# Attention and expert kernel: side work of TensorE in pieces over the slots, first stacks filled another way

**Profile.** The page is one execution under the profiler, slowest core; times in us unless marked ns, Lnnn a source line. Parts: engine busy times, 40 slices in busy tenths (PEclk is TensorE's granted clock), DMA queues, the critical chain, the costliest instruction groups (busy, mean ns, idle before and its releaser), DMA issues. The chain is left out here.

```text
span 1360.5 us, 21962 instructions
## 1 busy us (share of the span) xinstructions
PE 1252.7 (92%) x5564; PEld 689.3 (51%) x5565; DVE 686.2 (50%) x1178; ACT 523.7 (38%) x992; POOL 696.4 (51%) x602
## 2 busy tenths in 40 slices
PE   4999999999999999999932599999999999989998
PEld 2444454444544544544312344444444444479997
DVE  3677666676666667666349322222222222226666
ACT  1365555555555655555610122222222222212221
POOL 1387777687787777777835422222222222035443
PEclk7699899899999999999965699999999999989999
DMA  6555635445645544544045142222222222248787
GB/s 179 144 142 149 165 116 149 123 125 142 164 120 145 155 117 125 157 133 111 17 182 205 39 124 87 87 89 93 93 93 93 86 86 90 69 161 286 265 280 229
DMA packets 93921, 184.06 MB, mean 135 GB/s; under 512 B 11408, under 2 KB 13968, under 8 KB 93888
## 3 DMA queue, kind: packets, MB, share of 16 engines
q1 hardware_dynamic: 83008, 148.00, 37.3%
q0 software_dynamic: 10880, 35.66, 8.4%
HBM read 130.60 MB, written 52.49 MB: 135 GB/s over the span
## 5 line engine op out<-in xcount | busy, mean ns | idle before, releaser
L664 DVE TENSOR_REDUCE row_max<-bank 128x1 f32<-128x512 f32 x512 | 335.9, 686 | 154.9 <-PE bank L498 148.6
L608 ACT ACTIVATE probsT<-bank 128x512 f32<-128x512 f32 x512 | 291.9, 597 | 243.0 <-PE bank L510 227.5
L387 POOL TENSOR_TENSOR key_sum<-key_sum,probsT 128x1024 f32<-128x1024 f32 x128 | 301.9, 2371 | 40.2 <-ACT probsT L608 40.2
L498 PE MATMUL bank<-k_stack,q_stack 96*128 96x512 f32 x512 | 270.0, 531 | 15.1 <-DVE row_max L664 12.3
L1192 PE MATMUL bank<-gate_up_sb,rows_T 128*128 x576 | 273.7, 598 | 1.6 <-ACT rows_T L1127 1.6
L383 POOL TENSOR_TENSOR key_sum<-probsT 128x1024 f32<-128x1024 f32 x64 | 151.6, 2378 | 123.2 <-ACT probsT L608 122.3
L510 PE MATMUL bank<-q_stack,k_stack 99*128 99x512 f32 x512 | 211.9, 415 | 0.9 <-ACT probsT L608 0.9
L498 PEld LDWEIGHTS bank<-k_stack,q_stack 96*128 96x128 f32 x512 | 102.2, 200 | 199.5 <-DVE row_max L664 128.9
L1192 PEld LDWEIGHTS bank<-gate_up_sb,rows_T 128*128 128x128 f32 x576 | 104.8, 192 | 106.7 <-issue 106.7
L520 PE MATMUL bank<-probsT,vals 128*32 128x512 f32 x1024 | 146.1, 644 | 0.7 <-ACT probsT L608 0.7
L1078 POOL COPY row_prob<-slot_prob 128x1 f32 (+1 forms) x72 | 13.2, 183 | 258.7 <-DVE rows_scaled L1093 255.6
(11 more groups left out here) (141 smaller groups left out, 1512.7 us busy)
## 6 DMA issues: line engine op xcount, KB each, us to landing
expert_rows_dram<-rows_out SPq DMA_DIRECT2D x72, 256.0 KB, 2.1
k_stack<-hi_dram SPq DMA_DIRECT2D x64, 256.0 KB, 4.0
q_stack<-hi_dram SPq DMA_DIRECT2D x64, 256.0 KB, 6.7
x_row<-in_x SPq DMA_DIRECT2D x16, 512.0 KB, 3.7
hi_dram<-q_hi SPq DMA_DIRECT2D x32, 256.0 KB, 2.0
lo_dram<-q_lo SPq DMA_DIRECT2D x32, 256.0 KB, 2.0
k_stack<-lo_dram SPq DMA_DIRECT2D x32, 256.0 KB, 4.9
q_stack<-lo_dram SPq DMA_DIRECT2D x32, 256.0 KB, 6.3
```

What stands on the lines that cost most here:

```text
L387: nc.gpsimd.tensor_tensor(total, total, probs(k), ALU.add).then_inc(added, 1)
L498: nc.tensor.matmul(logit_bank[i % 2][:, :], q_stack[par][g][0:K_LOGIT, h, q * P:(q + 1) * P], k_stack[par][g][0:K_LOGIT, h, :], start=True ...
L608: nc.scalar.activation(probsT[:, j, :], key_bank[j % 2][:, :], ACT.Exp, scale=SCALE).then_inc(probs_ready, 1)
L664: nc.vector.tensor_reduce(row_max[g][:, i:i + 1], logit_bank[i % 2][:, :], AX.X, ALU.max)\
```

**Old kernel.**

- median of 3 runs: 1361.45 us (1361.18 to 1362.42)
- profiled execution: its time, its span: 1362.26 us, 1360.5 us
- TensorE busy: 1252.7 us (92%)
- VectorE, ScalarE, GpSimd busy: 686.2, 523.7, 696.4 us

**Reference program.**

```python
xt = jnp.transpose(x, (0, 2, 1)); q = xt @ Wq.T
qh = q.reshape(B, T, NH, dk).transpose(0, 2, 1, 3)
scores = scale * jnp.einsum('bhqd,bhkd->bhqk', qh, qh)
logits = (scores * cmask + (1.0 - cmask) * NEG) * rmask
attn = jax.nn.softmax(logits, axis=-1)
ctx = jnp.einsum('bhqk,bhkd->bhqd', attn, qh)
hidden = jnp.transpose(ctx_joined @ Wo.T, (0, 2, 1))
...
# hidden: tokens (B*D, T); the two best of 8 experts by hidden @ router_w, and a shared expert
out = x + shared(hidden) + experts(hidden)
```

**Change tried.** Each piece of side work has a list of slots and goes over them in parts; the bank is waited for at the first part and handed on after the last. The two banks are dealt out anew, x_row and mask_wide have two buffers each and are loaded a row earlier. Projections are masked and emptied at slots of their own; the low part is taken one step earlier by GpSimd, and the normalisation one slot later. The first unit's stacks are filled straight from q_hi and q_lo in SBUF, head by head; the second's are stored and loaded by ScalarE's queue.

```diff
-MISC = [("v1", 7, 0), ("prev_sums1", 9, 1), ("proj1", 10, 0), ("max1", 11, 1), ("prev_hid0", 14, 0),
-        ("prev_hid1", 16, 1), ("prev_hidT0", 19, 0), ("prev_hidT1", 21, 1), ("v0", 23, 0), ("sums0", 25, 1),
-        ("proj0", 26, 0), ("max0", 27, 1), ("prev_router", 30, 0)]
+MISC = [("v1", (2, 3), 0), ("proj1", (4, 7), 1), ("prev_sums1", (9,), 0), ("prev_hid0", (10, 14), 1),
+        ("max1", (11,), 0),
+        ("prev_hid1", (16, 18), 0), ("v0", (19,), 1), ("proj0", (20, 22), 1), ("prev_hidT0", (23,), 0),
+        ("sums0", (25,), 0), ("prev_hidT1", (26,), 1), ("max0", (27,), 0), ("prev_router", (28, 30, 31), 0)]
+MASKED_AT = {"proj1": 8, "proj0": 23}
+EMPTIED_AT = {"proj1": 8, "proj0": 24}
...
+        def fill_stacks(eng, par, g):
+            hi, lo = (part[g, :, :, :].rearrange("h d t -> d h t") for part in (hi_dram, lo_dram))
+            for stack, parts in ((k_stack[par][g], (hi, hi, lo)), (q_stack[par][g], (hi, lo, hi))):
+                for r, part in enumerate(parts):
+                    eng.dma_start(stack[r * DK:(r + 1) * DK, :, :].bitcast(F32), part)\
+                        .then_inc(stack_loaded[par][g], 16)
...
+            def load_heads(g):
+                sp.wait_ge(lo_ready, 1)
+                for h in range(HPU):
+                    for stack, parts in ((k_stack[0][g], (q_hi[g], q_hi[g], q_lo[g])),
+                                         (q_stack[0][g], (q_hi[g], q_lo[g], q_hi[g]))):
+                        for r, part in enumerate(parts):
+                            sp.dma_start(stack[r * DK:(r + 1) * DK, h, :].bitcast(F32),
+                                         part[h * DK:(h + 1) * DK, :].bitcast(F32)).then_inc(head_loaded[h], 16)
...
-            load_x(0)
+            load_x(0, 0)
             sp.dma_start(mask_rows[:, :], cond).then_inc(mask_loaded, 16)
+            load_x(1, 1)
...
-            store_split(0, 0, 0, 0)
-            store_split(0, 0, 0, 1)
-            load_stacks(0, 0, 0)
-            load_x(1)
-            store_split(0, 0, 1, 0)
-            store_split(0, 0, 1, 1)
-            load_stacks(0, 0, 1)
             sp.wait_ge(mask_split, 1)
...
+            load_heads(0)
...
-                        if k == NQ - 1 and exists(kind, g, 3):
+                        if k == 2 and exists(kind, g, 3):
                             b3, _, g3 = place(b, par, g, 3)
                             lower(b3, g3)
...
+            def use_part(name, count, part, parts, f, *args):
+                i = BANK_OF[name]
+                if part == 0 and not is_int(count, 0):
+                    pe.wait_ge(emptied[i], count)
+                last = f(misc[i], part, parts, *args)
+                if part == parts - 1:
+                    last.then_inc(written[i], 1)
...
-                if i == 0:
+                if isinstance(n, int) and n < NJ:
+                    if q == 0:
+                        pe.wait_ge(head_loaded[h], STACK_LOADS)
+                elif i == 0:
                     pe.wait_ge(stack_loaded[par][g], nth(b, par, STACK_LOADS))
...
             weights("woT", woT[:, :, :])
+            for ready, src, dst in ((hi_ready, q_hi[1], hi_dram), (lo_ready, q_lo[1], lo_dram)):
+                act.wait_ge(ready, 2)
+                act.dma_start(dst[1, :, :, :].rearrange("h d t -> (h d) t"), src[:, :].bitcast(F32)).then_inc(split_stored, 16)
+            act.wait_ge(split_stored, 2 * SPLIT_STORES)
+            fill_stacks(act, 0, 1)
...
-                if j == 11 and sums in names:
+                if j == 12 and sums in names:
                     if g == 1 and kind != FIRST:
                         dve.wait_ge(written[BANK_OF["prev_hid1"]], misc_count(b, kind, "prev_hid1") + 1)
                     normalise(bs, gs)
```

More of the change, by code:

```diff
@@ L40 @@
 FIRST, MIDDLE, PENULT, LAST = range(4)
-MISC = [("v1", 7, 0), ("prev_sums1", 9, 1), ("proj1", 10, 0), ("max1", 11, 1), ("prev_hid0", 14, 0),
-        ("prev_hid1", 16, 1), ("prev_hidT0", 19, 0), ("prev_hidT1", 21, 1), ("v0", 23, 0), ("sums0", 25, 1),
-        ("proj0", 26, 0), ("max0", 27, 1), ("prev_router", 30, 0)]
+MISC = [("v1", (2, 3), 0), ("proj1", (4, 7), 1), ("prev_sums1", (9,), 0), ("prev_hid0", (10, 14), 1),
[4 more added lines that the diff above has]
+EMPTIED_AT = {"proj1": 8, "proj0": 24}
 MISC_SETUP = [("wqT", 0), ("p0", 1), ("p1", 0), ("first_v0", 1), ("woT", 0), ("p2", 1), ("first_max0", 0)]
-MISC_TAIL = [("tail_sums1", 1), ("tail_hid0", 0), ("tail_hid1", 1), ("tail_hidT0", 0), ("tail_hidT1", 1),
+MISC_TAIL = [("tail_sums1", 0), ("tail_hid0", 1), ("tail_hid1", 0), ("tail_hidT0", 0), ("tail_hidT1", 1),
              ("tail_router", 0)]
@@ L140, in build @@
         router_sb = sb("router_sb", [P, KT, E])
-        x_row = sb("x_row", [P, KD, T])
+        x_row = [sb(f"x_row{par}", [P, KD, T]) for par in range(2)]
         mask_rows = sb("mask_rows", [B, T])
         mask_k = sb("mask_k", [B, T])
-        mask_wide = sb("mask_wide", [P, T])
+        mask_wide = [sb(f"mask_wide{par}", [P, T]) for par in range(2)]
         mask_dram = nc.dram_tensor("mask_dram", [2, B, T], F32)
@@ L166, in build @@
         hidT = sb("hidT", [P, KD, KT, P])
-        x_loaded = sem("x_loaded")
+        x_loaded = [sem(f"x_loaded{par}") for par in range(2)]
         weights_loaded = [sem(f"weights_loaded{i}") for i in range(2)]
@@ L173, in build @@
         mask_stored = sem("mask_stored")
-        wide_loaded = sem("wide_loaded")
+        wide_loaded = [sem(f"wide_loaded{par}") for par in range(2)]
+        head_loaded = [sem(f"head_loaded{h}") for h in range(HPU)]
         split_stored = sem("split_stored")
@@ L238, in passed, with load_x @@
                 sp.sem_inc(sp_waits_passed, 1)
-            def load_x(b):
-                if not is_int(b, 0):
-                    sp.wait_ge(qm_ready, 2 * b)
+            def load_x(b, par):
+                if not (isinstance(b, int) and b < 2):
+                    sp.wait_ge(qm_ready, 2 * b - 2)
                     passed()
-                sp.dma_start(x_row[:, :, :], x[bass.ds(b, 1)].rearrange("o (k p) t -> p (o k) t", p=P))\
-                    .then_inc(x_loaded, 16)
-                sp.dma_start(mask_wide[:, :], cond[bass.ds(b, 1), :].broadcast_to([P, T])).then_inc(wide_loaded, 16)
+                sp.dma_start(x_row[par][:, :, :], x[bass.ds(b, 1)].rearrange("o (k p) t -> p (o k) t", p=P))\
+                    .then_inc(x_loaded[par], 16)
+                sp.dma_start(mask_wide[par][:, :], cond[bass.ds(b, 1), :].broadcast_to([P, T]))\
+                    .then_inc(wide_loaded[par], 16)
+            def load_heads(g):
[6 more added lines that the diff above has]
+                                         part[h * DK:(h + 1) * DK, :].bitcast(F32)).then_inc(head_loaded[h], 16)
             def store_split(b, par, g, part):
@@ L268, in load_stacks @@
                 passed()
[L269 to L273, removed]
+                fill_stacks(sp, par, g)
             def load_mask_row(b, par, g):
@@ L290, in store_hidden @@
             def store_hidden(b, copied):
-                for i in range(2):
-                    sp.wait_ge(emptied[i], copied[i])
+                for name, count in copied:
+                    sp.wait_ge(emptied[BANK_OF[name]], count + 1)
                     passed()
@@ L297, in _ @@
             sp.sem_inc(hidden_stored, 16)
+            sp.sem_inc(split_stored, SPLIT_STORES)
+            sp.sem_inc(stack_loaded[0][0], STACK_LOADS)
             sp.dma_start(w_nat[:, 0, :, :], wq.rearrange("(m p) d -> p m d", p=P)).then_inc(weights_loaded[0], 16)
-            load_x(0)
+            load_x(0, 0)
             sp.dma_start(mask_rows[:, :], cond).then_inc(mask_loaded, 16)
+            load_x(1, 1)
             sp.dma_start(w_nat[:, 1, :, :], wo.rearrange("(m p) d -> p m d", p=P)).then_inc(weights_loaded[1], 16)
             sp.dma_start(router_sb[:, :, :], router_w.rearrange("(k p) e -> p k e", p=P)).then_inc(router_loaded, 16)
-            store_split(0, 0, 0, 0)
-            store_split(0, 0, 0, 1)
-            load_stacks(0, 0, 0)
-            load_x(1)
-            store_split(0, 0, 1, 0)
-            store_split(0, 0, 1, 1)
-            load_stacks(0, 0, 1)
             sp.wait_ge(mask_split, 1)
@@ L325, in body @@
                 for g in range(G):
-                    if g == 1 and exists(kind, 1, 3):
-                        load_x(b + 2)
+                    if g == 0 and exists(kind, 1, 3):
+                        load_x(b + 2, par)
                     if exists(kind, g, 2):
@@ L331, in body @@
                     if g == 1 and kind != FIRST:
-                        store_hidden(b - 1, [misc_count(b, kind, f"prev_hid{i}") + 1 for i in range(2)])
+                        store_hidden(b - 1, [(name, misc_count(b, kind, name)) for name in ("prev_hid0", "prev_hid1")])
+                    if exists(kind, g, 3):
+                        store_split(*place(b, par, g, 3), 0)
                     if exists(kind, g, 1):
@@ L336, in body @@
```

(100 more changed lines are left out.)

**Effect.** Faster: a run takes 1.7% less time than it did.

The changed kernel takes 1337.30 us (median of 4 runs, 1336.92 to 1340.52) against 1361.32 us: a ratio of 0.9832, with a 95% interval of 0.9811 to 0.9853, or 24.0 us less. The time is inside the range that was given, and the gain is about twice the 12 us that the sum had.

The account below looks back on a forecast made before the run. The prediction took TensorE, nearly always busy until the attention ends, to bound the kernel, so only shorter waits would count. From 1361.5 us it took 10 for the start and 2 for the rows: 1349 us, range 1332 to 1360.

Parts of the forecast that it names:

- the 12 us that the sum had: Whole kernel: 10 us from an earlier unit 0 and 2 us over all from the rows, taken off 1361.5 us.
- only what shortens TensorE's waits counts: Until the attention ends: TensorE is nearly always busy, so only shortening its waits was taken to save time.
- one undisturbed row of 39.03 us: Attention rows: one row, 39.03 us long, from which the forecast worked out bubbles of about 2.5 us a row.
- fillers of bubbles: Attention rows: slots without other work take 0.71 us where two products need 0.47; pieces fill most of these bubbles.
- a bank wait as their price: Router's first piece, slot 28: it waits for the maxima of slot 27, about 1.1 us, 0.6 of it there before.
- The start, 10 us: Kernel start: head-by-head loads from SBUF and early x let unit 0 end about 10 us earlier.
- The rows' balance, 2 us: Attention rows: filled bubbles against bank waits and more product switches roughly balance, gaining 2 us over all.
- The two waits: Each row, banks reused sooner: TensorE waits about 1.0 us at proj0's first piece and 1.1 at the router's.
- switching products more often: Attention rows: pieces make TensorE change products more often, costing about 0.3 us.
- The way to a slower end: 15 rows: bank waits half a microsecond longer, bubbles stay half; loses 13.5 against 10 won, 1365 us; slower had chance 0.08.

**Why the forecast had the direction and half of the size.**

**The main cause, which the sum did not have: TensorE's granted clock.** The forecast took it that, until the attention ends, only what shortens TensorE's waits counts. That step failed. In the kernel before, TensorE fell from 2.4 to 1.2 GHz right behind the router's products in eight of twelve rows: a row that held a long fall took 43.15 us and one that held none 39.05. Over the twelve rows the granted clock was 0.96 before and 1.00 after, and the rows took 485.28 and 466.92 us, 18.4 less. At the 39.05 us of an undisturbed row, twelve would have taken 468.6 us before, so 16.7 of the 18.4 us are the clock and 1.7 the schedule. The forecast took one undisturbed row of 39.03 us for all; comparing the distances of all rows would have shown that they differ, and the granted clock row by row why, though not that splitting the router evens them.

What holds the clock up is the router. Its products of 8 columns ran as 16 matmuls in a row for 1.71 us in slot 30; after, they run as 4, 6 and 6 with products of 512 columns between. With everything new but the router whole again the kernel took 1357.49 us, 20 us more. On the old schedule and start, with x loaded a row earlier as in the change, splitting the router brought 1348.25 us (1361.44 for the kernel before). On the kernel before itself, useless columns added to an unmoved, unsplit router brought 1343.82 us (1363.31 without them). The profile counts TensorE as busy for all of the 3.27 us around the router ahead of a fall to 0.51, so its busy time does not show such a stretch. The Trainium skill (TensorE: Matmul & The Clock Gate, Part 1) says that the clock is set by how busy TensorE has been lately. The traces agree that what TensorE did before the fall decides, but being busy by the profile's count was not enough here: in the same 1.71 us, 8 columns let the clock fall and 64 did not.

That the time fell inside the range is therefore partly luck. The forecast had the router's pieces only as fillers of bubbles, with a bank wait as their price; all the rest of the change, with the router whole, gained 3.9 us (1357.49 against 1361.44; the interval allows 0.4 to 6.1).

**The start, 10 us: mis-sized.** The stacks of the first unit come head by head, six loads for each head, and the forecast had 0.45 us for an issue and 2 us for the landing. The first head was forecast for about 18 us and used at 18.84, the last for about 27 (26 by the forecast's own terms). But an issue took about 0.6 us, and heads two and three were waited for by 4.02 and 2.01 us. The last load of head three, on SyncE's timeline after:

```profile
23.83 0.59 SPq L269 DMA_DIRECT2D q_stack<-q_hi  x1
```

Its issue ends at 24.42, where the forecast's terms give 21.1 (18 issues from 12.98 us on, when the first low part was due), and the head is used at 30.80, 6.4 us later and not 2: of 7.7 us that head three was late, 3.3 are the issues and 4.4 the landing. TensorE's turn of the first unit's row maxima, which follows its last logits product, came 4.4 us earlier (37.86 against 42.24) and not 10. The price of the issues was taken from loads out of memory. That of the landing held for the first head alone (2.0 us); in the trace before, the loads of the stacks took 4.0 to 6.7 us from issue to landing (medians of the first 50 us). The second unit's loads from ScalarE's queue ran at the same time: in the 4.97 us up to the third head, the core's DMA engines were busy throughout. Windows after (stretch, length, busy us of PE, PEld, DVE, ACT and POOL, granted clock, DMA share, GB/s):

```profile
25.83:30.80 4.97, 2.61 (x4) 1.07 (x5) 2.58 (x4) 0.00 (x0) 0.00 (x0) 0.50 1.06 247
```

The Trainium skill (DMA: Bandwidth & Descriptors, Issuing engines are not separate DMA queues) says that transfers of several engines' queues share the same 16 DMA engines. The trace agrees: in that stretch the packets of SyncE's queue took 56.9% of the 16 engines' time and those of ScalarE's 48.9%. No run has the new start without ScalarE's loads, so what the sharing cost is not shown.

By the copy of the first row's router results (119.37 us after, 120.94 before) only 1.6 of the 4.4 us were left. TensorE waited 2.27 us for the third unit's stack, and its clock stood at 0.60 in the 4.3 us behind that wait. Early loads of x are a likely part of the cause, argued and not shown: the five kernels that load x and its mask a row earlier, the changed one among them and with either start, waited 2.0 to 3.4 us for that stack, and the two that do not (the kernel before and the one with the wider router), 0 and 0.68 us. The load of x, which the forecast had only as a gain, is issued there just ahead of the stack's loads (41.97 and 43.00 us). The new start alone (early x with it) took 1357.41 us against 1361.44; of these 4.0 us the profile shows 1.4 ahead of the first router copy, and 2.6 in rows where the clock fell.

**The rows' balance, 2 us: small as forecast, about 4 measured.** At full clock a row takes 38.93 us against 39.05, so filled bubbles and new bank waits nearly cancel. The two waits, for v0's copy and for the row maxima, were forecast at 1.0 and 1.1 us and measured 0.54 and 0.89; the 0.3 us for switching products more often was not measured apart. The two rows behind the twelve gain more, 2.3 us: 36.56 and 31.60 us against 38.06 and 32.41, the latter read from the old schedule with the widened router, whose clock stays up there. With the router whole and all other pieces as in the change, a row at full clock takes 39.06 us (163.18 to 202.24): in such a row the other pieces gain nothing that shows.

**The way to a slower end** (longer bank waits, bubbles half filled, 1365 us) did not come. Its price, 0.9 us in each of 15 rows, was too low by its own terms: two waits of half a microsecond more are 1.0 us already, which leaves nothing for the unfilled bubbles.

**What to carry to other kernels.**

Compare the same stage over all its repetitions before pricing one: here rows of 39, 40.5 and 43 us were a clock that fell, and the granted clock by window showed where. Narrow products that stand together can lower the clock for the 3 to 10 us behind them, though TensorE counts as busy. Spread them between wide ones, or widen them where that takes no longer, as with 64 columns in place of 8 here. For the first transfers of a kernel, price each issue and what else is on the DMA engines, not the landing of the first one alone.

**What the hardware showed unexpectedly.**

- Added work made the kernel faster: with all 128 router products (8 a row, two matmuls each in the trace) eight times as wide and the added results unused, the kernel before went from 1363.31 to 1343.82 us. The router itself took 1.71 us in TensorE's timeline either way.
- An issue of a 64 KB transfer from SBUF to SBUF held SyncE's queue for about 0.6 us, against 0.43 for a 256 KB load from memory (q_stack from hi_dram, before). After, on SyncE's timeline:

```profile
20.03 0.59 SPq L269 DMA_DIRECT2D q_stack<-q_hi  x1
```
